# Graph network, sum passes: 49 instead of 25 tiles brought by single-row transfers with byte addresses

**Trace summary.** One profiled execution on the slowest core, in us unless ns is written; L12 is line 12 of the kernel. 1 busy time (PEld: TensorE's weight loads), 2 busy tenths in 40 slices (PEclk: granted clock), 3 DMA queues, 4 the chain that ended last, 5 costly groups with the idle time before them and its releaser, 6 DMA issues. The chain is left out here.

```text
span 6493.2 us, 126912 instructions
## 1 busy us (share of the span) xinstructions
PE 3250.7 (50%) x16357; PEld 2654.2 (41%) x16358; DVE 3390.0 (52%) x10621; ACT 1023.8 (16%) x4116; POOL 4215.0 (65%) x4632
## 2 busy tenths in 40 slices
PE   4666666684444444402444445844444483444441
PEld 3555555543444444401333334433333343333331
DVE  5666666665666666674433334733333343333334
ACT  1111111133444444410000001400000020000000
POOL 3777777525766666525777776477777716777773
PEclk9777777755666565555555556855555585555555
DMA  2111111101211111111111111311111131111111
GB/s 61 49 48 49 48 48 48 34 16 44 56 50 50 50 50 49 44 30 46 54 55 55 54 55 62 145 51 54 55 55 55 53 158 60 55 55 54 55 54 42
DMA packets 228690, 357.21 MB, mean 55 GB/s; under 512 B 107537, under 2 KB 148900, under 8 KB 228212
## 3 DMA queue, kind: packets, MB, share of 16 engines
q0 software_dynamic: 132256, 274.73, 15.2%
q1 hardware_dynamic: 82268, 74.12, 3.3%
q10 hardware_dynamic: 13688, 4.21, 0.3%
HBM read 290.61 MB, written 62.12 MB: 54 GB/s over the span
## 5 line engine op out<-in xcount | busy, mean ns | idle before, releaser
L1011 PE MATMUL bank<-ring,member 128*128 x5280 | 1353.6, 437 | 1950.0 <-SPq L976 1259.9
L940 DVE TENSOR_TENSOR acc<-acc,bank 128x128 f32 x3520 | 1004.9, 285 | 2006.8 <-PE bank L1011 1552.6
L1011 PEld LDWEIGHTS bank<-ring,member 128*128 128x128 f32 x5280 | 1164.6, 325 | 2138.8 <-issue 2138.8
L754 POOL DMA_INDIRECT ring<-rel_table,rel_tile x1614 | 1543.2, 956 | 674.2 <-issue 438.9
L1101 POOL DMA_INDIRECT ring<-soft_table,row_numbers x880 | 849.3, 965 | 393.5 <-issue 265.8
L754 POOL DMA_INDIRECT ring<-in_x,src_tile x832 | 845.2, 1016 | 288.8 <-issue 266.6
L754 POOL DMA_INDIRECT ring<-gin_table,src_tile x807 | 773.0, 958 | 262.8 <-issue 221.8
L1229 PE MATMUL bank<-ring,member 128*128 128x132 f32 x1760 | 428.6, 419 | 611.9 <-ACT member L1167 477.1
L1229 PEld LDWEIGHTS bank<-ring,member 128*128 128x128 f32 x1760 | 377.5, 313 | 632.1 <-issue 533.6
L814 DVE TENSOR_TENSOR member<-col,node 128x512 f32<-128x512 f32 x660 | 455.4, 690 | 39.6 <-issue 39.1
L911 PE MATMUL bank<-own,attn_member_t 128*128 x1760 | 363.9, 371 | 60.0 <-issue 54.5
(11 more groups left out here) (271 smaller groups left out, 4222.2 us busy)
## 6 DMA issues: line engine op xcount, KB each, us to landing
ring<-rel_table ACTq DMA_DIRECT2D x3328, 0.5 KB
ring<-rel_table SPq DMA_DIRECT2D x3072, 0.5 KB
ring<-gin_table ACTq DMA_DIRECT2D x1664, 0.5 KB
ring<-rel_table,rel_tile POOLq DMA_INDIRECT x1614, 2.5
rel_table<-gin_nodes_rows SPq DMA_DIRECT2D x49, 512.0 KB, 2.6
rel_table<-rel_nodes_rows SPq DMA_DIRECT2D x49, 512.0 KB, 2.6
ring<-gin_table SPq DMA_DIRECT2D x1536, 0.5 KB
ring<-soft_table,row_numbers POOLq DMA_INDIRECT x880
```

Source lines behind the costliest of these rows:

```text
L754: pool.indirect_dma_start(out=K.ring[:, slot, 0:D], out_offset=None, in_=table, in_offset=bass.IndirectOffsetOnAxis(ap=index[:, at:at + 1] ...
L940: nc.vector.tensor_tensor(into, into, banks[u.s % 2][:, k * P:(k + 1) * P], ALU.add).then_inc(added, 1)
L1011: last = nc.tensor.matmul(banks[u.s % 2][:, k * P:(k + 1) * P], K.member[:, u.s, k, :], at_slot(K, slot[k], D), start=True, stop=True)
```

**Timings so far.**

| | us |
|---|---|
| median of 3 runs (6488.51 to 6488.71) | 6488.56 |
| the profiled execution's own time | 6494.99 |
| its span | 6493.2 |
| VectorE busy | 3390.0 |
| TensorE busy | 3250.7 |
| GpSimd busy | 4215.0 |
| ScalarE busy | 1023.8 |

**Reference program.**

```python
sum_hu = jax.ops.segment_sum(node_features[src], dst, num_segments=N)      # GIN
xw = jnp.einsum('nc,rco->rno', h, W)
agg = jax.ops.segment_sum(xw[et, src], dst, num_segments=N)                # each relation layer
```

**Modification.** Every 16th tile from the 48th on (49 in a pass) is brought by row instead of every 32nd (25), with 8 ring slots for them instead of 4. The lists in HBM now hold byte offsets (row number times 512), and the transfer is written as 512 bytes of a flat byte view that starts at the register's value. Registers are loaded 32 at a time instead of 8. ScalarE has 25 of the tiles, SP 24; SP issues up to 17 rows after each landing that it tells.

```diff
-BY_ROW, ROW_SLOTS, BURST = 32, 4, 8
+BY_ROW, ROW_SLOTS, BURST = 16, 8, 32
+BY_SP, BY_ACT, OF, FIRST_BY_ROW, ROWS_PER_UNIT = (0,), (1,), 2, 48, 17
...
-            nc.vector.tensor_copy(rel_i[:, :], rel_f.rearrange("p g c -> p (g c)")).then_inc(rel_ready, 1)
+            for into, rows in zip(row_bytes, (src_f, rel_f)):
+                nc.vector.tensor_scalar(into, rows.rearrange("p g c -> p (g c)"), float(4 * D), None,
+                                        ALU.mult).then_inc(bytes_ready, 1)
...
+def tile_slot(T):
+    return T % TILE_RING if T % BY_ROW else TILE_RING + T // BY_ROW % ROW_SLOTS
+
+def tiles_by_row(g, turns):
+    return [T for T in range(FIRST_BY_ROW, g.tile_units * UNIT, BY_ROW) if T // BY_ROW % OF in turns]
+
+class ByRow:
+    def __init__(self, nc, g, K, M, table, tiles, summed):
+        ...
+        self.flat, self.last = table.rearrange("n d -> (n d)").bitcast(U8), (table.shape[0] - 1) * 4 * D
...
+    def bring(self, eng, engine, T, r):
+        if r == 0 and T >= BY_ROW * ROW_SLOTS:
+            eng.wait_ge(self.summed, (T - BY_ROW * ROW_SLOTS + self.g.blocks - 1) // UNIT + 1)
+        if r % BURST == 0:
+            self.numbers[engine] = self.nc.values_load_multi_w_load_instructions(
+                self.list[T % P:T % P + 1, T // P, r:r + BURST], engines=(engine,), min_val=0, max_val=self.last,
+                skip_runtime_bounds_check_because="edges name nodes of the graph")[1]
+        at = self.numbers[engine][r % BURST]
+        eng.dma_start(self.K.ring[r:r + 1, tile_slot(T), 0:D].bitcast(U8),
+                      self.flat[bass.ds(at, 4 * D)].rearrange("(a d) -> a d", a=1)
+                      ).then_inc(self.rows_in[T // BY_ROW % ROW_SLOTS], 16)
...
+def tell_landed_and_bring(sp, g, gathered, landed, rows, mine):
+    slots = TILE_RING // UNIT
+    arrived, waiting = [0] * slots, [(T, r) for T in mine for r in range(P)]
+    for v in range(g.tile_units):
+        T = v * UNIT
+        arrived[v % slots] += 16 * (UNIT - (T in rows.tiles))
+        sp.wait_ge(gathered[v % slots], arrived[v % slots])
+        if T in rows.tiles:
+            rows.after_rows(sp, T)
+        sp.sem_inc(landed, 1)
+        for _ in range(ROWS_PER_UNIT):
+            if waiting and (waiting[0][0] - BY_ROW * ROW_SLOTS + g.blocks) // UNIT + 3 <= v:
+                sp_row = waiting.pop(0)
+                rows.bring(sp, mybir.EngineType.SP, *sp_row)
...
-            if by_row and at % BY_ROW == 0 and at:
+            if at in by_row:
                 continue
...
-        for j in range(BURST):
-            eng.dma_start(self.K.ring[first + j:first + j + 1, row_slot(T), 0:D],
-                          self.table[bass.ds(numbers[j], 1), :]).then_inc(self.rows_in[T // BY_ROW % ROW_SLOTS], 16)
...
         @block.scalar
         def _(act):
-            act.wait_ge(list_in, 16)
-            for T in range(BY_ROW, tiles, 2 * BY_ROW):
-                rows.after_free(act, T)
-                for n in range(P // BURST):
-                    rows.bring(act, mybir.EngineType.Activation, T, n * BURST)
+            act.wait_ge(by_row.list_in, 16)
+            for T in by_act:
+                for r in range(P):
+                    by_row.bring(act, mybir.EngineType.Activation, T, r)
...
-        self.ring = sb("ring", [P, CHUNK_RING * CHUNK + ROW_SLOTS, ROW1])
+        self.ring = sb("ring", [P, TILE_RING + ROW_SLOTS, ROW1])
```

More of the change, by code:

```diff
@@ L8 @@
 I32 = mybir.dt.int32
+U8 = mybir.dt.uint8
 ALU = mybir.AluOpType
@@ L373, in build_graph @@
         spare = K.member[:, :, :, :].rearrange("p a k d -> p (a k d)").bitcast(I32)
-        rel_i, hand, hand_slot = spare[:, 0:NT], spare[:, NT:2 * NT], M.within(K.acc, 5 * NT, [P, NT], I32)
-        rel_ready, lists_kept, hand_chain = M.sem("rel_ready"), M.sem("lists_kept"), M.sem("hand_chain")
+        row_bytes = [spare[:, j * NT:(j + 1) * NT] for j in range(2)]
+        hand, hand_slot = item_mod.bitcast(I32), M.within(K.acc, 5 * NT, [P, NT], I32)
+        bytes_ready, lists_kept, hand_chain = M.sem("bytes_ready"), M.sem("lists_kept"), M.sem("hand_chain")
         consts = M.sem("consts")
@@ L392, in _ @@
             load_nodes(sp, 0, NB // 2)
-            sp.dma_start(row_lists[0].rearrange("p (g c) -> p g c", c=P), src_rows[:, :, :]).then_inc(lists_kept, 16)
-            sp.wait_ge(rel_ready, 1)
-            sp.dma_start(row_lists[1], rel_i[:, :]).then_inc(lists_kept, 16)
+            for j in range(2):
+                sp.wait_ge(bytes_ready, j + 1)
+                sp.dma_start(row_lists[j], row_bytes[j]).then_inc(lists_kept, 16)
             sp.wait_ge(lists_kept, 2 * 16)
@@ L475, in _, with by_hand_slots @@
             nc.vector.tensor_copy(K.cut_back[:, :, 1:CHUNK + 1], by_chunk[:, :, ::-1])
-            nc.vector.tensor_copy(rel_i[:, :], rel_f.rearrange("p g c -> p (g c)")).then_inc(rel_ready, 1)
-            def by_hand():
+            for into, rows in zip(row_bytes, (src_f, rel_f)):
+                nc.vector.tensor_scalar(into, rows.rearrange("p g c -> p (g c)"), float(4 * D), None,
+                                        ALU.mult).then_inc(bytes_ready, 1)
+            def by_hand_slots():
                 slot, tile = row(K.numbers, SLOT_NO), row(tile_i, SLOT_NO)
@@ L494, in _ @@
                 if a == 1:
-                    by_hand()
+                    by_hand_slots()
                 dve.wait_ge(table_ready, a + 1)
@@ L732, in at_block, with load_list, after_rows @@
     return t[:, bass.ds(b, 1), start:start + n].rearrange("p a d -> p (a d)")
-def row_slot(T):
-    return TILE_RING + T // BY_ROW % ROW_SLOTS
-def gather_tiles(nc, pool, K, g, table, index, gathered, summed, opened, by_row=False):
+def tile_slot(T):
[4 more added lines that the diff above has]
+    def __init__(self, nc, g, K, M, table, tiles, summed):
+        self.nc, self.g, self.K, self.summed, self.tiles = nc, g, K, summed, tiles
+        self.flat, self.last = table.rearrange("n d -> (n d)").bitcast(U8), (table.shape[0] - 1) * 4 * D
+        self.list = M.sb("list_by_row", [P, g.groups, P], I32)
+        self.list_in, self.rows_in = M.sem("list_in"), [M.sem(f"rows_in{b}") for b in range(ROW_SLOTS)]
+        self.numbers = {}
+    def load_list(self, eng, row_list):
+        eng.dma_start(self.list[:, :, :], row_list.rearrange("p (g c) -> p g c", c=P)).then_inc(self.list_in, 16)
+    def bring(self, eng, engine, T, r):
[9 more added lines that the diff above has]
+                      ).then_inc(self.rows_in[T // BY_ROW % ROW_SLOTS], 16)
+    def after_rows(self, eng, T):
+        brought = sum(t <= T and (T - t) % (BY_ROW * ROW_SLOTS) == 0 for t in self.tiles)
+        eng.wait_ge(self.rows_in[T // BY_ROW % ROW_SLOTS], 16 * P * brought)
@@ L743, in gather_tiles @@
+def gather_tiles(nc, pool, K, g, table, index, gathered, summed, opened, by_row=()):
     slots = TILE_RING // UNIT
@@ L750, in gather_tiles @@
             at = v * UNIT + k
-            if by_row and at % BY_ROW == 0 and at:
+            if at in by_row:
                 continue
-            slot = row_slot(at) if at % BY_ROW == 0 else at % TILE_RING
-            pool.indirect_dma_start(out=K.ring[:, slot, 0:D], out_offset=None, in_=table,
+            pool.indirect_dma_start(out=K.ring[:, tile_slot(at), 0:D], out_offset=None, in_=table,
                                     in_offset=bass.IndirectOffsetOnAxis(ap=index[:, at:at + 1], axis=0),
@@ L764, in tell_landed @@
         sp.sem_inc(landed, 1)
[L767 to L783, removed]
-        for j in range(BURST):
-            eng.dma_start(self.K.ring[first + j:first + j + 1, row_slot(T), 0:D],
-                          self.table[bass.ds(numbers[j], 1), :]).then_inc(self.rows_in[T // BY_ROW % ROW_SLOTS], 16)
-    def after_landed(self, eng, T):
-        m = T // BY_ROW
-        eng.wait_ge(self.rows_in[m % ROW_SLOTS], 16 * P * (m // ROW_SLOTS + (m % ROW_SLOTS > 0)))
 def tile_slots(nc, engine, K, u):
@@ L953, in sum_items @@
         opened = M.sem("opened")
[L954 to L957, removed]
+        by_sp, by_act = tiles_by_row(g, BY_SP), tiles_by_row(g, BY_ACT)
+        by_row = ByRow(nc, g, K, M, table, by_sp + by_act, summed)
         block = ctx.enter_context(nc.Block())
@@ L961, in _ @@
         def _(pool):
-            gather_tiles(nc, pool, K, g, table, index, gathered, summed, opened, by_row=True)
+            gather_tiles(nc, pool, K, g, table, index, gathered, summed, opened, by_sp + by_act)
         @block.sync
         def _(sp):
[L966 to L981, removed]
+            by_row.load_list(sp, row_list)
+            sp.wait_ge(by_row.list_in, 16)
+            tell_landed_and_bring(sp, g, gathered, landed, by_row, by_sp)
         @block.scalar
         def _(act):
-            act.wait_ge(list_in, 16)
-            for T in range(BY_ROW, tiles, 2 * BY_ROW):
-                rows.after_free(act, T)
-                for n in range(P // BURST):
-                    rows.bring(act, mybir.EngineType.Activation, T, n * BURST)
```

(4 more changed lines are left out.)

**Estimate beforehand.** GpSimd's gathers were taken to bound the three sum passes; 24 fewer save 31 us each, 92 in all, but a near tie with ScalarE's rows leaves about 21 a pass, giving 6425 us, range 6385 to 6560.

**Outcome.** Change in run time: +14.3%.

The kernel takes 7417.09 us (median of 4 runs, 7408.59 to 7419.57) beside 6488.64 before (median of 4): ratio 1.1427, 95% interval 1.1407 to 1.1446, 928 us slower. The forecast was 6425.

What follows compares the result with a forecast made beforehand.

Steps and rivals of the forecast that it cites:

- What bounds the pass before: Sum passes: GpSimd sets the pace with 807 gathers, one per 1.278 us; TensorE waits for tiles to land.
- Gathers saved, 24 x 1.278 = 31 us a pass: GpSimd in each sum pass: 807 gathers become 783, saving 31 us, 92 in all, if single-row transfers keep up.
- Cost of a row, 0.317 us on ScalarE: ScalarE's issue: without register arithmetic and move, a row falls from 0.527 to 0.317 us, 3200 rows take 1015 us a pass.
- The gap: Inside a burst on ScalarE: time between transfer, register arithmetic and move, 0.124 us together, 0.041 each.
- The load of 32 registers: ScalarE's register load: about 1.41 us for 32 values, or 0.044 a row instead of 0.103.
- strongest way to slower: ScalarE's issue: the move stays, a row costs 0.388 us, a pass 1241, kernel about 7100; slower overall had chance 0.30.
- SP lighter, its rows hidden by the 64-tile ring: SP in each pass: with 24 tiles, its 17 rows between two landings cost no time.
- Rows carried out as fast as they are issued: Sum passes: single-row transfers were timed by issue alone, 3200 rows on ScalarE in 1015 us; no execution limit was given.
- the likeliest case of the forecast: Sum passes: gathers (1001 us) and ScalarE's rows (1015 us) nearly tie, each pass about 21 us shorter.

**Why the prediction was wrong.**

**Outright: the main cause.** 49 tiles a pass are 6272 single rows, and ScalarE and SP cannot bring them in the time of the gathers. Two limits, almost equal, each put a pass at about 1300 us: ScalarE's time to issue its rows, and a ceiling of 4.8 rows a microsecond on what both queues get carried out beside GpSimd's gathers. ScalarE's 3200 rows took 0.416 us each, 1330 us in a pass, where the gathers need about 1000. The passes grew from 1036 to 1346 us, three times 309, which is the whole 928 us. With the same new transfers but 25 tiles by row the kernel took 6474.7 us (0.9974 of before), with 33 tiles 6461.0 (0.9948).

**What bounds the pass before: right.** GpSimd's gathers, one per 1.278 us, set it. With 33 tiles by row 799 gathers started at one per 1.273 us.

**Gathers saved, 24 x 1.278 = 31 us a pass: no longer what bounds, and tested only in part.** The 24 gathers were taken away, and GpSimd then waited 299.7 us of a pass for slots (35.9 before). Where the rows kept up (33 tiles, 8 gathers fewer than with 25) the passes went from 1030.3 to 1023.3 us on average: 7 us, where that price gives 10.

**Cost of a row, 0.317 us on ScalarE: the first step that failed.** It assumed that register arithmetic and MOVE both go. Only the arithmetic went: the trace has 3200 MOVEs of 29 ns for the 3200 rows. The period inside a burst fell from 0.385 to 0.319 us instead of to 0.270: 0.229 transfer, 0.029 MOVE, two gaps of about 0.03. The gap had been mis-sized too, 0.041 for 0.030, since the first transfer after each load takes 0.46 and had been spread over the others. The load of 32 registers was put at 1.41 us, from loads of 8 and 16 in two different stages; it took 2.298, 61 ns for each register beyond the eighth instead of 24. At 0.319 a row, with the load and the long first transfer, a burst is about 12.8 us, 0.40 a row, 1280 us a pass; with 25 tiles by row, where nothing piled up, it took 13.0, which makes 1300. The forecast's strongest way to slower named the MOVE and 7100 us, though its range ended at 6560; it had the direction and half of the mechanism, with the load and the ceiling missing.

**SP lighter, its rows hidden by the 64-tile ring: also wrong.** SP's 3072 rows cost 0.408 us each by the same MOVE and loads, 1254 us of a pass, of which it waited for 5.7. That is above the gathers' 1000 too. It didn't set the pass only because ScalarE and the ceiling took longer: with the addresses of SP's rows fixed it waited 240 us a pass, and the kernel took 7410.7.

**Rows carried out as fast as they are issued: the second step that failed, an assumption that was never priced.** With all loads and MOVEs taken out (fixed addresses, other rows brought) the kernel still took 7334.9 us. Rows issued but not begun piled up to about 60 in each queue, the transfer instruction grew from 0.271 to a median of 0.351 us on ScalarE, and the two queues together made 4.82 rows a microsecond. With ScalarE alone on fixed addresses (SP's tiles gathered by GpSimd), its 3200 rows took 969 us instead of 1292 and the kernel 6440.9: the limit is shared. 6272 rows at 4.82 a microsecond are 1301 us. So even the likeliest case of the forecast, had its row price held, would have come out near 7335.

The packets show what that ceiling is shared with. From 3400 to 3800 us of the changed kernel there is no moment without a packet of a row or of a gather; before, 56% of the time was such, and with 33 tiles by row 28%. 209 of the gathers' packets of 4096 bytes, nearly one for each of 241 gathers, lasted over 0.6 us, 226 us together, never two at once, and 106 rows began inside them where 1085 would by chance. With all addresses fixed no row began inside them, where 931 would by chance. Once the gathers had ended, waiting rows of ScalarE's queue went at 5.75 a microsecond. So rows and gathers take turns on one shared path.

The Trainium skill, page "DMA: Bandwidth & Descriptors", section "Issuing engines are not separate DMA queues", says that transfers of ScalarE, SP and GpSimd run on the same 16 DMA engines whichever issued them; the packets above agree. Its section "Why a DMA increments its semaphore by 16 and not by 1" adds that a transfer can run on fewer of the 16, down to one, and that those from SP and ScalarE take the lowest-numbered. Each row here is one packet of 512 bytes and one of 4, so it runs on one engine, and by that rule the rows of both queues meet on the same one. The trace agrees that they share one path, but doesn't name the engine. The packets of ScalarE's queue, before and after, for 4608 more rows:

```profile
q10 hardware_dynamic: 13688, 4.21, 0.3%
...
q10 hardware_dynamic: 22904, 6.59, 1.2%
```

**How the two limits share the loss.** They nearly coincide: 1280 to 1300 us a pass by ScalarE's issue time, about 1300 by the ceiling, 1330 measured. Below the ceiling issue time alone governs: with 8 registers a load instead of 32 a row cost 0.465 us, about 2 rows in each queue were issued but not begun, and the kernel took 7896.9 us. Cheaper issue alone gave back 82 us of the 928 when loads and MOVEs were gone from both queues (7417.1 to 7334.9); fewer rows lift both: with 33 tiles by row the kernel took 6461.0. How the 30 us of a pass above either limit divide between them is not shown, nor why a gather's packet, 0.22 us before, takes 0.6 to 1.7 at the ceiling.

**What to carry to other kernels.**

When work is moved from a saturated engine to two queues of small transfers, three numbers are to be checked against the time of the stage: rows times issue period on the busier queue, with register loads and every MOVE in it; rows of all queues together against the rate at which single transfers are carried out beside the other transfers of the stage (here 4.8 a microsecond beside 0.6 gathers); and the gain of the engine relieved. An instruction between two transfers is taken as staying until a trace shows it gone. A queue near its limit shows in the count of rows issued but not begun: 30 in each queue of the changed kernel, under 2 before. The transfer instruction itself is a late sign. With 30 waiting its median was still 0.229 us; it grew, from 0.271 to 0.353 with fixed addresses, once 44 or more waited. Its mean lay above its median before as well (0.258 and 0.229 us), by the first transfer after each load.

**What the runs showed of the hardware that was not expected.**

- Beside 0.6 gathers a microsecond, single-row transfers of ScalarE and SP together were carried out at no more than about 4.8 a microsecond (3.3 from ScalarE alone, where issue was the limit; 5.75 from its backlog once the gathers had ended). With all addresses fixed about 60 stood in each queue, 24 us between issue and packet instead of 0.9; in the changed kernel it was 30 and 13 us.
- At that load the 512-byte packets were longer: a mean of 26 ns before (25.7 to 26.2 by queue, from 3400 to 3800 us), 95 and 105 ns in the changed kernel, many of them 150 to 350 ns.
- A single-row transfer with its address fixed at build time takes longer to issue on ScalarE, 0.271 us, than one with the address in a register, 0.229; on SP 0.252 and 0.225. The MOVE and one gap, 0.059 together, weigh a little more than the difference, so a row came to 0.303 instead of 0.319.
- A register load from SBUF on ScalarE took 0.828 us for 8 values and 2.298 for 32. Per row that is 0.103 and 0.072: 32 at a time is still cheaper, by much less than the count suggests.
